# Three TensorE jobs and a gate product moved in the order of a software-pipelined transformer block

### What does this kernel compute?

```python
h = embed_table[x] @ proj_up.T                     # (32, 512) ids, rank 64 -> 192
h = h + attention(layernorm(h))                    # 6 heads, d_qk 128, d_v 64
h = h + ffn(layernorm(h))                          # 192 -> 768 -> 192, gelu
# attention: xPos rotary on q and k, causal decay mask, no softmax,
out = (q @ k.T * scale * decay) @ v
g = group_norm(out)                                # one mean and variance for each head over 64 x 512
return (g * silu(x @ Wg)) @ Wo
# ffn: the first 6 tokens of a sequence go through routed small networks, the rest through fc1 and fc2
```

### What does the change do?

On TensorE, pair 0's group norm product goes behind the transposes of pair 1's keys and states, the embeddings' transposes go behind `hidden(b, 3)`, and pair 2's group norm product goes behind the first two output products. The ring's order follows. ScalarE does `gelu(b, 3)` before the embeddings' copy, and VectorE does pair 1's gate product before pair 0's head moments. All instructions stay the same.

```diff
@@ ring_jobs
-    jobs += [rotary(1, 3), hidden(0), rotary(2, 0), hidden(1), gate(1), gn(0)] + turned[1] + [states[1]]
-    jobs += [hidden(2), rotary(2, 1)] + [("emb_t_ready", 0, 1, NEXT)] + [hidden(3)] + scores[1]
+    jobs += [rotary(1, 3), hidden(0), rotary(2, 0), hidden(1), gate(1)] + turned[1] + [states[1], gn(0)]
+    jobs += [hidden(2), rotary(2, 1), hidden(3), ("emb_t_ready", 0, 1, NEXT)] + scores[1]
@@ ScalarE, body
                     gelu(b, 2)
+                if has_back:
+                    gelu(b, 3)
                 if has_next:
                     emb_evac(i + 1)
-                if has_back:
-                    gelu(b, 3)
                 gn_apply(i, 0)
@@ TensorE, body
                 project_gate(i, 1)
-                gn_moments(i, 0)
                 turn_keys(i, 1)
                 turn_states(i, 1)
+                gn_moments(i, 0)
                 if has_back:
                     hidden(b, 2)
                 project(i, 2, 1)
+                if has_back:
+                    hidden(b, 3)
                 if has_next:
                     turn_embeddings(i + 1)
-                if has_back:
-                    hidden(b, 3)
                 scores(i, 1, 0)
@@ TensorE, body
                     second_layer(b, 3)
+                out_project(i, 0, (0, 1))
                 gn_moments(i, 2)
-                out_project(i, 0, (0, 1))
@@ VectorE, body
                 rotary(i, 2, 0)
+                gate_product(i, 1)
                 head_moments(i, 0)
-                gate_product(i, 1)
                 if has_next:
                     split_embeddings(i + 1)
```

### Where does the old version spend its time?

The page is one execution under the profiler, slowest core; times in us unless marked ns, Lnnn a source line. Parts: engine busy times, 40 slices in busy tenths (PEclk is TensorE's granted clock), DMA queues, the critical chain, the costliest instruction groups (busy, mean ns, idle before and its releaser), DMA issues.

```text
span 1705.7 us, 38440 instructions
## 1 busy us (share of the span) xinstructions
PE 1617.2 (95%) x12676; PEld 1439.7 (84%) x12676; DVE 1331.4 (78%) x3105; ACT 888.2 (52%) x1618; POOL 732.7 (43%) x678
## 2 busy tenths in 40 slices
PE   6789999999999999999999999999999999999988
PEld 3678888888898888889888888988888988888877
DVE  3787888878888888787887878878788788787852
ACT  3455555555555555555455555555555555555533
POOL 1544444444443444444354444444444444444310
PEclk9899999999999999999999999999999999999999
DMA  8000000000000000000000000000000000000042
GB/s 219 5 4 13 12 9 12 8 8 12 12 12 9 8 12 8 12 12 11 11 8 12 9 12 12 9 12 8 8 12 12 12 9 8 12 9 12 10 124 82
DMA packets 45092, 34.40 MB, mean 20 GB/s; under 512 B 10320, under 2 KB 40976, under 8 KB 44880
## 3 DMA queue, kind: packets, MB, share of 16 engines
q1 hardware_dynamic: 40976, 29.94, 6.3%
q0 software_dynamic: 4096, 4.20, 1.4%
HBM read 21.24 MB, written 12.88 MB: 20 GB/s over the span
## 4 chain that ended last, share of the span: by engine, by line
PE 75%; DVE 15%; issue 5%; ACT 4%; DMA 1%; POOL 0%; DVEq 0%; ACTq 0%; POOLq 0%
PE resid L959 12%; PE ring L895 10%; PE resid L926 7%; PE ring L947 5%; PE ring L876 4%; PE ring L907 4%; PE ring L864 3%; PE ring L831 3%; PE ring L949 3%; DVE rot_c L1202 3%; PE ring L832 3%; DVE rot_s L1203 2%; PE ring L911 2%; DVE gn_st L1241 2%; ACT rot_s L624 2%
## 5 line engine op out<-in xcount | busy, mean ns | idle before, releaser
L514 POOL TENSOR_TENSOR q_t<-rot_c,rot_s 128x512 f32<-128x512 f32 x192 | 244.4, 1273 | 281.2 <-DVE rot_s L1203 277.3
L514 POOL TENSOR_TENSOR kr<-rot_c,rot_s 128x512 f32<-128x512 f32 x192 | 243.6, 1275 | 228.5 <-DVE rot_s L1198 183.4
L959 PE MATMUL resid<-fc,hid 128*128 128x192 f32 x1536 | 279.4, 331 | 0.7 <-ACT hid L674 0.4
L959 PEld LDWEIGHTS resid<-fc,hid 128*128 128x128 f32 x1536 | 248.6, 190 | 18.0 <-ACT hid L674 9.8
L895 PE MATMUL ring<-q_t,k_t 128*128 128x128 f32 x1536 | 192.0, 279 | 0.9 <-DVE rot_s L1198 0.9
L895 PEld LDWEIGHTS ring<-q_t,k_t 128*128 128x128 f32 x1536 | 183.0, 193 | 9.4 <-issue 6.5
L623 ACT ACTIVATE rot_s<-ring 64x512 f32<-64x512 f32 x192 | 114.0, 594 | 138.0 <-PE ring L832 135.8
L614 ACT ACTIVATE k_t<-ring 128x512 f32<-128x512 f32 x192 | 104.6, 596 | 151.3 <-PE ring L864 151.3
L674 ACT ACTIVATE hid<-ring,fc_b 128x512 f32<-128x512 f32 x192 | 131.9, 687 | 97.5 <-PE ring L949 95.9
L947 PE MATMUL ring<-x_t,fc_hi 128*128 128x512 f32 x576 | 176.8, 415 | 1.4 <-DVE x_t L1293 1.4
L1202 DVE TENSOR_TENSOR rot_c<-ring,cos_q 128x512 f32<-128x512 f32 x192 | 131.5, 685 | 50.5 <-ACT rot_s L624 50.5
(11 more groups left out here) (157 smaller groups left out, 3484.3 us busy)
## 6 DMA issues: line engine op xcount, KB each, us to landing
out<-res SPq DMA_DIRECT2D x32, 192.0 KB, 2.0
out<-res SPq DMA_DIRECT2D x32, 96.0 KB
out<-res SPq DMA_DIRECT2D x32, 91.5 KB
emb<-in_table,ids POOLq DMA_INDIRECT x128
sin_q<-in_sin_t SPq DMA_DIRECT2D x6, 256.0 KB, 7.4
sin_k<-in_sin_t SPq DMA_DIRECT2D x3, 512.0 KB, 6.7
sin_k<-in_ain_t SPq DMA_DIRECT2D x4, 384.0 KB, 5.4
sin_q<-in_ain_t SPq DMA_DIRECT2D x4, 384.0 KB, 6.5
```

The source lines that it names most:

```text
L514: nc.gpsimd.tensor_tensor(o, rot_c[:, n % 3, :], rot_s[:, n % 3, :], ALU.add).then_inc(s_rot, 1)
L959: last = mm(hb[t // 2][:, (t % 2) * D:(t % 2 + 1) * D], hid[:, m, t * P:(t + 1) * P], fc2[:, m, :], start=False, stop=m == NF - 1, skip_gr ...
```

### How fast was the old version?

| what | value |
|---|---|
| median of three runs | 1709.29 us |
| the profiled execution, its span | 1707.57 us, 1705.7 us |
| PE (TensorE matmul) busy | 1617.2 us, 95% |
| PEld (TensorE weight load) busy | 1439.7 us, 84% |
| DVE (VectorE), ACT (ScalarE), POOL (GpSimd) busy | 1331.4, 888.2, 732.7 us |
| the chain that ended last | PE 75%, DVE 15%, issue 5%, ACT 4% |
| granted TensorE clock, mean | 0.993 |
| one turn (pair 2's product at 845.61 us to the next at 895.71 us) | 50.10 us |
| PE busy and PE waits at L919, 420 to 1500 us | 1050.00 us; 27.0 us in 42 waits |

### Faster or slower?

The kernel now needs 1.1% less time.

The changed kernel takes 1689.53 us (median of four runs, 1687.83 to 1689.9) against 1709.26 us, a ratio of 0.9885 with a 95% interval of 0.9869 to 0.99. That is 19.7 us less. The profiled execution took 1687.83 us, its span is 1686.0 us.

A forecast was written before the change was run, and what follows sets the result against it. TensorE was taken to bound the loop, busy 95% of the span. Gains of 0.25 x 30 + 0.27 x 32 + 0.05 x 31 sum to 17.7 us, so 1692 us, range 1682 to 1702.

The forecast's parts named there:

- Embeddings: Embeddings' transposes on TensorE: hidden(3) ahead covers most of their 0.33 us wait for the split; 0.25 us in 30 turns.
- Pair 2: Pair 2's product on TensorE: two output products move into its 0.59 us wait; gain 0.27 us in 32 turns.
- Pair 0: Pair 0's product behind the transposes: 0.89 us wait covered, but rotary(2, 0)'s bank makes TensorE wait again; 0.05 us gained.
- Adding up the terms: Whole loop: the three moves' gains summed, 0.25 x 30 + 0.27 x 32 + 0.05 x 31 = 17.7 us.
- The gate product: On VectorE, in front of the head moments: fills the time until pair 0's later product lands; no size given.
- The forecast's way to slower: Pair 0's bank wait ends some 0.7 us later, VectorE reaching rotary(2, 0) later; about 1714 us.

### Why was the prediction right in its time, and where its steps missed?

The main cause: TensorE, which bounds the loop, stopped waiting for VectorE at two places of each turn, 0.33 us ahead of the embeddings' transposes and 0.59 us ahead of pair 2's group norm product; of the second, 0.33 us came back as a new wait, so a turn fell from 50.10 to 49.46 us. Each of these two moves alone took the kernel from about 1708.5 to 1699.02 us, and both together, without the other two edits, to 1689.43 us; the whole change gave 1689.53 us. The forecast was 1692 us, in a range of 1682 to 1702.

- **Embeddings.** The forecast had hidden(3) cover most of a wait of 0.33 us and counted 0.25. The mechanism was right, the term too small: the whole wait went. The stretch around it fell by 0.35 us a turn, and the move alone gave 9.5 us, 0.32 us in each of 30 turns, with a turn 0.34 us shorter in its trace. The copy behind the transposes, forecast to come 1.5 us later, came 1.0 us later (2.70 us after hidden(2) before, 3.66 us after) and held nothing up, as forecast.
- **Pair 2.** The forecast took two of four output products to move into the wait of 0.59 us, with four weight loads of 0.63 us, and counted 0.27 us without saying why so little of it. The size came out (0.25 us a turn in the trace; 9.5 us for the move alone, 0.30 us in each of 32 turns), but by luck, as the account was wrong. The four weight loads, 0.68 us after the change, are two products with two loads each, all of the moved work, and they fill the whole wait; about half was given back at a place that the forecast had not looked at, the residual product, which now waits 0.33 us for VectorE to take the last result out of its bank. The forecast looked for a limit at the gated attention rows that the last output products need; those are done 0.07 us before they are needed, so they are close to limiting but did not.
- **Pair 0.** The forecast said that covering its wait of 0.89 us would gain only 0.05 us, since the product, by its new place in the ring of six PSUM banks, needs a bank that VectorE reads until late. That held: the wait came back as 0.82 us, ended by that read. With the product moved one job further, and the embeddings' split ahead of its moments on VectorE, the same wait, 0.83 us, stood ahead of hidden(2), which then takes that bank, and the time was 1687.1 us. Without pair 0's move the time was the same as with it, 1689.43 us; by the traces the move is worth 0.04 us a turn.
- **Adding up the terms.** The forecast summed three moves as if each stood alone, and this step failed for pair 0: its 0.05 us holds only beside the embeddings' move. Pair 0's product and the gate product moved alone made the kernel slower, 1721.93 us, 13.4 us above before: the product comes 1.1 us later against VectorE's work, and a tiny step behind it, which had run in 0.16 us ahead of GpSimd's sum, now falls into the sum and takes 0.93 us. Before, the sum held up the cast of the embeddings' split instead (0.80 us, now 0.29); with the hold now further up the list, the split's second half starts 0.38 us later, and TensorE waits 0.77 us for it instead of 0.33. In the whole change hidden(3), now in front of the transposes, hides this. The Trainium skill, "SBUF — State Buffer", "Who interferes with whom", calls this a lock held for the whole instruction; here the tiny step ended 0.02 us after GpSimd's sum, which agrees.
- **The gate product.** The forecast called it a filler. It is a condition: with it put back behind the head moments, the changed kernel took 1732.86 us, 43 us more, as TensorE waited 1.21 us a turn for the bank that the gate product frees. That made most turns 1.04 us longer, 32 us in all; another 9 us came from six turns in which the granted clock fell to 0.50 for about 3 us behind this wait, for a reason that is not shown.

The forecast's way to slower, a bank wait of pair 0 that ends later, did not occur; with the gate product put back TensorE instead waited for another bank, that of rotary(2, 1).

### What carries over to other kernels?

In a ring of buffers, a job moved behind others takes another job's slot: before counting a covered wait as gained, look up who read that slot last and when. After filling a wait, look for the next wait on the bounding engine within the gained time, beside the ones that stand in the profile already. And test moves singly as well as together: one that is neutral in the whole can cost 13 us alone, and one that is a mere filler can be what keeps another from costing 43.

### What did the runs show of the hardware?

A VectorE step on 128x1 numbers (gn_sq, two inputs in SBUF) took 0.16 us when it started ahead of GpSimd's sum of two SBUF tiles, and 0.93 to 0.97 us when it started inside it, each time ending 0.02 us behind the sum; 0.6 us more between VectorE's L1198 and this step decided which. The cast of the embeddings' split (L1140, 128x256, one input in SBUF) took 0.28 to 0.29 us behind the sum and, started inside it, 0.80 us in the kernel before and 1.25 us with the split ahead of the head moments, each time ending 0.14 us behind the sum. In the kernel before, the gate product (L1209), which reads one input from PSUM, kept its 0.68 us while the sum ran.
